# Row maxima of the first attention from four 64x64 matmul tiles, and exponentials of one chunk of keys at a time

## The chip, the cores and the metric

The kernel runs on one core of a Trainium2 chip. The time is the device time of one launch in microseconds (us); lower is better. The engines are named as in the profile: PE is TensorE's matmul side and PEld its weight loads, DVE is VectorE, ACT is ScalarE, POOL is GpSimd, SP is SyncE. PSUM has eight banks of 128 partitions by 512 f32 numbers; DVE and ACT read matmul results from there.

## The reference, cut to what matters

The input is a batch of two images with 256 channels and 64x64 pixels. The first layer (the change touches only this one) is group norm, then attention of 4 heads with 64 channels over all 4096 pixels, then a projection added to the input. Three more layers follow, unchanged.

```python
qkv = jnp.einsum('oc,bct->bot', w_qkv, xn) + b_qkv[None, :, None]
q, k, v = jnp.split(qkv_h, 3, axis=1)                  # (2*4, 64, 4096) each
w = jnp.einsum('bct,bcs->bts', q * scale, k * scale)   # 4096 x 4096 scores for each of 8 heads
w = jax.nn.softmax(w.astype(jnp.float32), axis=-1)
a = jnp.einsum('bts,bcs->bct', w, v).reshape(b, c, t)
h = jnp.einsum('oc,bct->bot', w_proj, a) + b_proj[None, :, None]
return (xf + h).reshape(b, c, *spatial)
```

The softmax divides out any number that is subtracted from a whole row of scores, so the number subtracted need not be the exact maximum; it only has to be near it.

## The kernel before

Scores are kept transposed: keys on the partitions, queries along the row. Work goes in **steps** `g = hh * 8 + tb`: 8 heads (2 images x 4) by 8 blocks of 512 queries, 64 steps. In a step all 4096 keys go by, as 32 chunks of 128 keys or 16 pairs of chunks (`NPAIR`), index `j`.

Queries and keys are stored split into a high and a low bf16 part. `q_hh` holds the high part of the queries twice (partitions 0 to 63 and 64 to 127). `k_hl` holds the low part of the keys in the first 64 partitions and the high part in the last 64, so one matmul over 128 rows gives high query times whole key. `q_lm` holds the row maxima (with minus sign) in rows of the first half and the low queries in the second half; `k_h1` holds rows of ones and zeros and the high keys. Scores of a chunk are `k_hl` by `q_hh` plus `k_h1` by `q_lm` (`scores`, L1532): that adds the rest of the product and subtracts the maximum at once. All of these are issued as two matmuls, one for each 64 output columns of the array (forms 128*64 in the profile), which run side by side.

The maxima for step g+1 are made during step g. A **unit** (`unit`, L1517) is 128 queries by 512 keys: two bf16 matmuls, `q_hh` by `k_hl`, into one PSUM bank, `mx[0]` or `mx[1]` in turn. DVE takes the maximum over the 512 keys (`unit_max`, L911), 32 units a step. A table (`UNITS_IN_SLOT`) says how many units stand in each pair's slot. When all are in, DVE combines them (`row_max`), PE turns them (`turn_max`, L1526), and ACT copies them into `q_lm` (`max_row`, L643). The next step can't start before that.

Pair j of a step: PE makes the scores of two chunks into one of two double banks `st[j % 2]`; ACT takes the exponential of 128x1024 scores in one instruction (L664) into `prob`, which has four pair buffers; PE multiplies the probabilities of pair j-1 with the values (`weighted_values`, L1545, f32) into `pvo`. POOL sums the probabilities of pairs 0 to 11 over the chunks, DVE those of pairs 12 to 15; both sums give the softmax's denominator.

Each step also makes one eighth of the next head's queries and keys (except in the last head): PE multiplies in slot 6 (`next_parts`, L1503), ACT writes the high parts in slot 7 (`high_parts`) and their second copies in slot 8 (`high_copies`), DVE the low parts in slot 8 (`low_parts`).

PE, ACT and DVE each run one list in program order; a wait in that list holds up all that stands behind it on that engine. The order of the lists is written out by hand in the three `step` functions. Ahead of step 0 stands `prepare_first`, which makes head 0's queries, keys and values and the maxima of step 0, in ten rounds. Ahead of heads 2, 4 and 6 the values of two heads are made in the four `st` banks (`values`).

Of the kernel before, what the change touches and what calls it, by code (L numbers as in the profile page):

```python
# [18 lines left out]
P = 128  # L19
# [3 lines left out]
TB = 512  # L23
# [15 lines left out]
UNITS = SUBS * NTB  # L39
UNITS_IN_SLOT = ((0, 2, 3, 2, 2, 2, 3, 3, 3, 3, 3, 3, 3, 0, 0, 0),  # L40
                 (0, 2, 3, 2, 2, 2, 5, 3, 2, 2, 3, 3, 3, 0, 0, 0))


def unit_slots(counts):

    slots, u = [], 0
    for n in counts:
        slots.append(list(range(u, u + n)))
        u += n
    assert u == UNITS  # L50
    return slots


SLOTS = [unit_slots(counts) for counts in UNITS_IN_SLOT]
LAST_UNIT_SLOT = 12
assert all(s[LAST_UNIT_SLOT] and not any(s[LAST_UNIT_SLOT + 1:]) for s in SLOTS)
# [5 lines left out]
PROJ_SLOT, HI_SLOTS, LO_SLOT = 6, (7, 8), 8  # L62
# [71 lines left out]
def build(nc, x, w_qkv_t, w_proj_t, vectors, w1_t, w_out_t, mlp_t, k_norm, rel_table, w2_qk, w2_v_t, w2_exp_t, out):  # L134
    ctx = ExitStack()
    with ctx:
# [68 lines left out]
        part_max = early([P, SUBS, NTB])  # L205
# [41 lines left out]
        def carve(n, *names, **sizes):  # L247
# [42 lines left out]
        bank = [st[0][:, 0, :], st[0][:, 1, :], st[1][:, 0, :], st[1][:, 1, :], mx[0][:, :], mx[1][:, :],  # L290
                pvo[:, :], misc[:, :]]

# [142 lines left out]
        def slots(hh, tb):  # L435
            return [[] for _ in range(NPAIR)] if last_step(hh, tb) else SLOTS[makes_next(hh)]

        def exps(g, j):
            return g * NPAIR + (j + 1)
# [80 lines left out]
        def _(pool):  # L520
# [54 lines left out]
            def sums(g):  # L575

                for j in range(1, POOL_PAIRS):
                    pool.wait_ge(exp_done, exps(g, j))
# [25 lines left out]
        def _(act):  # L604
            def attention_layer():
                def high_parts(hh, i, src):

                    q, k = slice(0, DH), slice(DH, P)
                    n = hh * NTB + i
                    act.wait_ge(qk_ready, n + 1)  # L610
                    for dst, half in ((q_hh[q, q_block(n)], q), (k_hl[k, hh % 2, i * TB:(i + 1) * TB], k)):
# [3 lines left out]
                def high_copies(hh, i):  # L615
                    q, k = slice(0, DH), slice(DH, P)
                    n, cols = hh * NTB + i, slice(i * TB, (i + 1) * TB)
                    act.wait_ge(hi_done, n * PARTS + 2)
                    for dst, src in ((q_hh[k, q_block(n)], q_hh[q, q_block(n)]),
                                     (k_h1[k, hh % 2, cols], k_hl[k, hh % 2, cols])):  # L620
                        act.activation(dst, src, ACT.Copy).then_inc(hi_done, 1)  # L621
# [6 lines left out]
                def prepare_first():  # L628
                    act.wait_ge(bv_ready, 1)
                    for i in range(NTB + V_LAG):  # L630
                        if i < NTB:
                            high_parts(0, i, st[i // 2 % 2][:, i % 2, :])
                            high_copies(0, i)
# [9 lines left out]
                def max_row(g):  # L643

                    act.wait_ge(max_turned, g + 1)
                    act.activation(q_lm[0:LO_ROW + 1, q_block(g)], misc[0:LO_ROW + 1, :], ACT.Copy)\  # L646
# [8 lines left out]
                def step(hh, tb):  # L655
                    g = hh * NTB + tb
                    for j in range(NPAIR):
                        act.wait_ge(st_ready, exps(g, j))
                        act.wait_ge(pv_done, g * NPAIR + (j + 1))
                        if j >= NBUF:  # L660
                            act.wait_ge(pool_sums, pool_summed(g, j - NBUF))
                        else:
                            act.wait_ge(dve_sums, g * DVE_PAIRS + (j + 1))
# [1262 lines left out]
```

## Time and profile before

| | |
|---|---|
| median of 3 runs | 3232.75 us (3230.24 to 3233.01) |
| the profiled execution | 3235.02 us |
| its span, first to last instruction | 3233.3 us |
| mean granted TensorE clock | 0.985 |
| PE busy | 3041.9 us, 94% |
| DVE busy | 2304.6 us, 71% |
| POOL busy | 1764.1 us, 55% |
| ACT busy | 1447.6 us, 45% |

The profile takes one execution. A row of a group of instructions gives the line of the kernel, the engine, the operation, what it writes and reads by name and shape, how many there are, their busy time in us and the mean of one in ns, and then how long the engine stood idle before them and for whom. Matmuls overlap, so the time that PE needs for a stream is read from the distance of the starts in the timeline, not from the duration of one. An f32 matmul of the program is two matmul instructions in the profile. All of the attention layer lies between some 40 us and 2640 us of the span.

### The profile page before, as it was taken

The numbers are of one execution on the slowest core, as the hardware profiler recorded it, in microseconds if no ns is written. First come the engines' busy times: TensorE is split into PE (matmuls) and PEld (weight loads), VectorE is DVE, ScalarE is ACT, GpSimd is POOL, SyncE is SP. The second block draws the span as 40 slices with busy tenths as digits, with TensorE's granted clock in tenths as the row PEclk, the third lists the DMA queues.
The fourth block names the chain that finished last, engine by engine and source line by source line (L and its number), as shares of the span: only waits on it lengthen the run. The fifth ranks groups of instructions, "written<-read, shape, count | busy, mean of one in ns | idle before, by whom it ended". The sixth has DMA issues, their size and how long they took to land.

```text
span 3233.3 us, 65845 instructions
## 1 busy us (share of the span) xinstructions
PE 3041.9 (94%) x27966; PEld 2120.1 (66%) x27966; DVE 2304.6 (71%) x3720; ACT 1447.6 (45%) x1719; POOL 1764.1 (55%) x838
## 2 busy tenths in 40 slices
PE   5999999999999999999999999999999969999994
PEld 3566777776777777576777777677788835555454
DVE  6788888877778878768788886788888752434454
ACT  2455555545555555345555554555545512222241
POOL 0577666766667777457766775677777840000000
PEclk9999999999999999999999999999999989999997
DMA  2000000000000000000000000000000040000002
GB/s 118 1 1 1 1 1 1 1 1 1 1 1 1 1 1 1 1 1 1 1 1 1 1 1 1 1 1 1 1 1 1 1 67 2 2 2 12 1 1 104
DMA packets 6643, 28.04 MB, mean 9 GB/s; under 512 B 864, under 2 KB 2272, under 8 KB 4320
## 3 DMA queue, kind: packets, MB, share of 16 engines
q1 hardware_dynamic: 6368, 24.00, 2.5%
q8 instruction: 219, 3.59, 0.5%
q14 instruction: 56, 0.46, 0.0%
HBM read 15.61 MB, written 8.39 MB: 7 GB/s over the span
## 4 chain that ended last, share of the span: by engine, by line
PE 81%; DVE 14%; issue 2%; ACT 1%; POOL 1%; ACTq 0%; POOLq 0%; DVEq 0%
PE st L1541 23%; PE pvo L1552 23%; PE mx L1522 12%; DVE arena L914 8%; PE misc L1512 3%; DVE arena L898 3%; PE st L1654 2%; PE mx L1654 2%; PE st L1673 2%; PE st L1570 2%; PE st L1741 2%; PE mx L1818 1%; PE st L1460 1%; PE mx L1779 1%; PE misc L1561 1%
## 5 line engine op out<-in xcount | busy, mean ns | idle before, releaser
L914 DVE TENSOR_REDUCE arena<-mx 128x1 f32<-128x512 f32 x2048 | 1348.3, 684 | 397.6 <-PE mx L1522 383.4
L585 POOL TENSOR_TENSOR arena<-arena 128x1024 f32<-128x1024 f32 x640 | 1509.1, 2358 | 165.7 <-ACT arena L664 118.8
L664 ACT ACTIVATE arena<-st 128x1024 f32<-128x1024 f32 x1024 | 1048.8, 1024 | 1162.8 <-PE st L1541 1150.6
L1552 PE MATMUL pvo<-arena 128*64 128x256 f32 x8192 | 1113.5, 380 | 5.7 <-ACT arena L664 5.6
L1541 PE MATMUL st<-arena 128*64 128x512 bf16 x8192 | 1117.0, 380 | 0.7 <-ACT arena L646 0.7
L1522 PE MATMUL mx<-arena 128*64 128x512 bf16 x4096 | 831.4, 383 | 45.2 <-DVE arena L914 41.6
L1552 PEld LDWEIGHTS pvo<-arena 128*64 128x64 f32 x8192 | 749.1, 137 | 164.1 <-ACT arena L664 9.9
L1541 PEld LDWEIGHTS st<-arena 128*64 128x64 bf16 x8192 | 641.2, 110 | 209.5 <-issue 2.2
L581 POOL TENSOR_TENSOR arena<-arena 128x1024 f32<-128x1024 f32 x64 | 150.8, 2355 | 686.8 <-ACT arena L664 686.8
L1522 PEld LDWEIGHTS mx<-arena 128*64 128x64 bf16 x4096 | 305.3, 109 | 309.2 <-DVE arena L914 218.6
L938 DVE TENSOR_TENSOR arena<-arena 128x1024 f32<-128x1024 f32 x128 | 159.7, 1248 | 70.3 <-ACT arena L664 69.6
L600 POOL IOTA arena<- 128x256 f32 x1 | 0.3, 346 | 371.6 <-DVE X L1230 371.6
L952 DVE RECIPROCAL misc<-misc 128x128 f32<-128x128 f32 x128 | 121.9, 954 | 2.7 <-PE misc L1561 2.7
L1512 PE MATMUL misc<-X,arena 128*64 128x512 f32 x448 | 122.3, 592 | 0.0
L934 DVE TENSOR_TENSOR arena<-arena 128x1024 f32<-128x1024 f32 x64 | 81.4, 1272 | 55.4 <-ACT arena L664 55.2
L1654 PE MATMUL mx<-arena 32*32 32x512 f32 x1152 | 83.7, 647 | 29.8 <-POOL arena L553 14.4
L898 DVE SCALAR_TENSOR_TENSOR arena<-misc,arena 64x512 bf16<-64x512 f32 x112 | 84.0, 750 | 3.6
L588 POOL TENSOR_TENSOR arena<-arena 128x512 f32<-128x512 f32 x64 | 82.2, 1284 | 5.0
L1654 PE MATMUL pvo<-arena 32*32 32x512 f32 x576 | 83.3, 649 | 0.0
L1654 PE MATMUL misc<-arena 32*32 32x512 f32 x576 | 82.7, 648 | 0.0
L621 ACT ACTIVATE arena<-arena 64x512 bf16<-64x512 bf16 x128 | 80.3, 628 | 3.2
L1654 PE MATMUL st<-arena 32*32 32x512 f32 x2304 | 81.5, 598 | 0.0
(257 smaller groups left out, 2026.0 us busy)
## 6 DMA issues: line engine op xcount, KB each, us to landing
X<-in_x SPq DMA_DIRECT2D x8, 1024.0 KB, 12.5
out<-X SPq DMA_DIRECT2D x8, 1024.0 KB, 9.2
arena<-in_rel_table SPq DMA_DIRECT2D x8, 364.5 KB, 16.4
arena<-in_w_qkv_t SPq DMA_DIRECT2D x1, 768.0 KB, 11.8
arena<-in_w_t SPq DMA_DIRECT2D x2, 288.0 KB, 4.3
arena<-in_w_t SPq DMA_DIRECT2D x1, 384.0 KB, 3.6
arena<-in_w_t SPq DMA_DIRECT2D x2, 192.0 KB, 4.3
arena<-in_w_proj_t SPq DMA_DIRECT2D x1, 256.0 KB, 12.0
```

The costliest lines, as they stand in the source:

```text
L581: pool.tensor_tensor(acc_pool[:, :, :], prob[:, 0, :, :], prob[:, 1, :, :], ALU.add).then_inc(pool_sums, 2)
L585: pool.tensor_tensor(acc_pool[:, :, :], acc_pool[:, :, :], prob[:, j % NBUF, :, :], ALU.add).then_inc(pool_sums, 1)
L664: act.activation(prob[:, j % NBUF, :, :], st[j % 2][:, :, :], ACT.Exp, scale=SCALE0).then_inc(exp_done, 1)
L898: dve.scalar_tensor_tensor(dst, src[half, :], b_qk[half, hh // NH, hh % NH:hh % NH + 1], hi, ALU.add, ALU.subtract).then_inc(lo_done, 1)
L914: dve.tensor_reduce(part_max[:, u % SUBS, u // SUBS:u // SUBS + 1], mx[u % 2][:, :], AX.X, ALU.max).then_inc(mx_free, 1)
L938: dve.tensor_tensor(acc_dve[:, :, :], acc_dve[:, :, :], prob[:, j % NBUF, :, :], ALU.add).then_inc(dve_sums, 1)
L952: dve.reciprocal(inv[:, cols], misc[:, cols]).then_inc(inv_ready, 1)
L1512: last = pe.matmul(misc[cols, :], w_head[:, k, cols], X[:, hh // NH, k, tb * TB:(tb + 1) * TB], start=(k == 0), stop=(k == KT - 1))
L1522: last = pe.matmul(mx[u % 2][half * DH:(half + 1) * DH, :], q_hh[:, q_block(g, u % SUBS * P + half * DH, DH)], k_hl[:, hh % 2, u // SUBS * ...
L1541: last = pe.matmul(st[j % 2][half * DH:(half + 1) * DH, c, :], k_side[:, par, first_key:first_key + DH], q_side[:, q_block(g)], start=(k_s ...
L1552: last = pe.matmul(pvo[half * DH:(half + 1) * DH, 0:QB], v_sb[:, 2 * j + c, h * DH:(h + 1) * DH], prob[:, j % NBUF, c, half * QB:(half + 1 ...
L1654: last = pe.matmul(part[to:to + QR, :], diag[n % 2][src, k, t, :], H[src, k, i * ROWS + dy:(i + 1) * ROWS + dy, dx:dx + IMG], start=(t == ...
```

## The change

The maxima are now made from the high parts alone: high query by high key, a product over 64 rows. The array is used as four 64x64 tiles: tile rows 0 to 63 take keys of one block of 512, tile rows 64 to 127 those of the next block, each with two column halves. A unit is now 128 queries by 1024 keys, four matmuls into the two banks of `mx[u % 2]`, and one DVE maximum over 1024. A step has 16 units, in eight **visits** of two units each (`VISITS`), at chunks 2, 6, 10, 13, 14, 18, 21 and 24.

For that the high keys must also lie in partitions 0 to 63, so the halves of `q_lm` and `k_h1` are swapped. `mx` now has four banks, so `st` has two: one bank for one chunk. `scores`, the exponential and `weighted_values` go by chunk instead of by pair: PE waits in `scores(g, c)` for the exponential of chunk c-2, and takes the probabilities of chunk c-2 behind it. ACT's four writes of high parts stand one each behind the exponentials of chunks 15, 16, 17 and 18. Both reciprocals stand in DVE's slot 3 instead of 3 and 4. In `prepare_first` the units of step 0 all use `mx[0]`, one at a time, since the banks of `mx[1]` take head 0's queries and keys.

```diff
-UNITS = SUBS * NTB
+UNITS = SUBS * NTB // 2
+VISIT_UNITS = 2
+VISITS = {2: 0, 6: 1, 10: 2, 13: 3, 14: 4, 18: 5, 21: 6, 24: 7}
+CHUNK = 2 * NPAIR
-PROJ_SLOT, HI_SLOTS, LO_SLOT = 6, (7, 8), 8
+PROJ_SLOT, HI_CHUNKS, LO_SLOT = 6, (15, 16, 17, 18), 8
...
-        st = [ctx.enter_context(nc.psum_tensor(f"st{i}", [P, 2, TB], F32)) for i in range(2)]
-        mx = [ctx.enter_context(nc.psum_tensor(f"mx{i}", [P, TB], F32)) for i in range(2)]
+        st = ctx.enter_context(nc.psum_tensor("st", [P, 2, TB], F32))
+        mx = [ctx.enter_context(nc.psum_tensor(f"mx{i}", [P, 2, TB], F32)) for i in range(2)]
...
+        first_bank = [bank[0], bank[1], bank[4], bank[5]]
...
+        def mx_of(g, u):
+            return mx[u % 2 if g > 0 else 0]
...
-                    for j in range(NPAIR):
-                        act.wait_ge(st_ready, exps(g, j))
-                        act.wait_ge(pv_done, g * NPAIR + (j + 1))
...
-                        act.activation(prob[:, j % NBUF, :, :], st[j % 2][:, :, :], ACT.Exp,
+                    for c in range(CHUNK):
+                        j = c // 2
+                        act.wait_ge(st_ready, exps(g, c))
+                        if c % 2 == 0:
+                            act.wait_ge(pv_done, g * NPAIR + (j + 1))
...
+                        act.activation(prob[:, j % NBUF, c % 2, :], st[:, c % 2, :], ACT.Exp,
                                        scale=SCALE0).then_inc(exp_done, 1)
...
-                        if makes_next(hh) and j == HI_SLOTS[0]:
-                            high_parts(hh + 1, tb, misc[:, :])
-                        if makes_next(hh) and j == HI_SLOTS[1]:
-                            high_copies(hh + 1, tb)
+                        if makes_next(hh) and c in HI_CHUNKS:
+                            high_part(hh + 1, tb, misc[:, :], HI_CHUNKS.index(c))
...
                 def unit_max(g, u):
                     dve.wait_ge(mx_ready, g * UNITS + (u + 1))
-                    dve.tensor_reduce(part_max[:, u % SUBS, u // SUBS:u // SUBS + 1], mx[u % 2][:, :], AX.X,
-                                      ALU.max).then_inc(mx_free, 1)
+                    dve.tensor_reduce(part_max[:, u % SUBS, u // SUBS:u // SUBS + 1],
+                                      mx_of(g, u)[:, :, :].rearrange("p r n -> p (r n)"), AX.X, ALU.max).then_inc(mx_free, 1)
...
                 def unit(g, u):
 
-                    hh = g // NTB
-                    pe.wait_ge(mx_free, g * UNITS + (u + 1))
+                    hh, s, key_blocks = g // NTB, u % SUBS, u // SUBS
+                    pe.wait_ge(mx_free, g * UNITS + (u + 1 if g > 0 else u + 2))
                     for half in range(2):
-                        last = pe.matmul(mx[u % 2][half * DH:(half + 1) * DH, :],
-                                         q_hh[:, q_block(g, u % SUBS * P + half * DH, DH)],
-                                         k_hl[:, hh % 2, u // SUBS * TB:(u // SUBS + 1) * TB], start=True, stop=True)
+                        for r, k_hi in enumerate((k_h1, k_hl)):
+                            rows, first = slice(r * DH, (r + 1) * DH), (2 * key_blocks + r) * TB
+                            last = pe.matmul(mx_of(g, u)[half * DH:(half + 1) * DH, r, :],
+                                             q_hh[rows, q_block(g, s * P + half * DH, DH)],
+                                             k_hi[rows, hh % 2, first:first + TB], start=True, stop=True,
+                                             tile_position=(r * DH, half * DH))
                     last.then_inc(mx_ready, 1)
...
-                def scores(g, j):
+                def scores(g, c):
 
                     par = g // NTB % 2
...
+                    if g > 0 or c >= 2:
+                        pe.wait_ge(exp_done, exps(g, c - 2))
+                    for k_side, q_side in ((k_hl, q_hh), (k_h1, q_lm)):
+                        for half in range(2):
+                            first_key = c * P + half * DH
+                            last = pe.matmul(st[half * DH:(half + 1) * DH, c % 2, :],
+                                             k_side[:, par, first_key:first_key + DH], q_side[:, q_block(g)],
+                                             start=(k_side is k_hl), stop=(k_side is k_h1))
                     last.then_inc(st_ready, 1)
...
+                    for c in range(CHUNK):
+                        if v_first and c < 2:
+                            pe.wait_ge(v_copied, hh // V_HEADS * NTB + (c + 5))
+                        scores(g, c)
+                        if c != 2 * PROJ_SLOT + 1:
+                            visit(c)
+                        if c < 2 and tail and not v_first:
+                            weighted_values(g - 1, CHUNK - 2 + c)
+                        if c == 2:
+                            pe.wait_ge(o_copied, g + 1)
+                        if c >= 2:
+                            weighted_values(g, c - 2)
+                        if tail and c == 2 * SUM_SLOT + 1:
+                            spread_total(g - 1)
+                        if c == 2 * PROJ_SLOT + 1:
+                            visit(c)
+                            if makes_next(hh):
+                                for k in range(KT):
+                                    next_parts(hh + 1, tb, k)
```

How the lists change is seen in three places. The first is PE's list in a step, from the scores of pair 6 to behind those of pair 7. `L1541` (after: `L1540`) are scores, `L1552` (after: `L1550`) the weighted values, `L1522` (after: `L1519`) the units, `L1512` (after: `L1507`) the next head's queries and keys; `x2` counts matmuls of the program. Before:

```order
L1541 MATMUL st<-arena 64x512 x8
L1522 MATMUL mx<-arena 64x512 x2
L1552 MATMUL pvo<-arena 64x256 x4
L1512 MATMUL misc<-X,arena 64x512 x2
L1522 MATMUL mx<-arena 64x512 x2
L1512 MATMUL misc<-X,arena 64x512 x2
L1522 MATMUL mx<-arena 64x512 x6
L1541 MATMUL st<-arena 64x512 x8
L1522 MATMUL mx<-arena 64x512 x2
L1552 MATMUL pvo<-arena 64x256 x4
```

And now, from chunk 12 to chunk 15:

```order
L1540 MATMUL st<-arena 64x512 x4
L1550 MATMUL pvo<-arena 64x256 x2
L1540 MATMUL st<-arena 64x512 x4
L1550 MATMUL pvo<-arena 64x256 x2
L1519 MATMUL mx<-arena 64x512 x8
L1507 MATMUL misc<-X,arena 64x512 x4
L1540 MATMUL st<-arena 64x512 x4
L1519 MATMUL mx<-arena 64x512 x8
L1550 MATMUL pvo<-arena 64x256 x2
L1540 MATMUL st<-arena 64x512 x4
```

Units stood between all parts of the list, one or two at a time; now eight matmuls (two units) stand together, eight times a step, behind scores (at chunk 13 behind the weighted values).

The second place is ACT's list in a step, around the high parts (`L612` and `L621`, after: `L611` and `L617`) among the exponentials (`L664`, after: `L662`). Before:

```order
L664 ACTIVATE arena<-st 128x1024 x7
L612 ACTIVATE arena<-misc,arena 64x512 x2
L664 ACTIVATE arena<-st 128x1024
L621 ACTIVATE arena<-arena 64x512 x2
L664 ACTIVATE arena<-st 128x1024 x6
```

And now:

```order
L662 ACTIVATE arena<-st 128x512 x14
L611 ACTIVATE arena<-misc,arena 64x512
L662 ACTIVATE arena<-st 128x512
L611 ACTIVATE arena<-misc,arena 64x512
L662 ACTIVATE arena<-st 128x512
L617 ACTIVATE arena<-arena 64x512
L662 ACTIVATE arena<-st 128x512
L617 ACTIVATE arena<-arena 64x512
L662 ACTIVATE arena<-st 128x512 x11
```

The four writes stood two and two behind exponentials of 1024; now each stands behind one of 512.

The third place is PE's list in `prepare_first`, one round of ten; `L1477` (after: `L1473`) makes head 0's queries and keys, `L1460` (after: `L1456`) its values. Before:

```order
L1477 MATMUL st<-X,arena 128x512 x2
L1522 MATMUL mx<-arena 64x512 x2
L1460 MATMUL pvo<-arena,X 128x128 x4
L1522 MATMUL mx<-arena 64x512 x2
L1460 MATMUL pvo<-arena,X 128x128 x4
L1522 MATMUL mx<-arena 64x512 x4
```

And now, one of eleven rounds:

```order
L1473 MATMUL st<-X,arena 128x512 x2
L1456 MATMUL pvo<-arena,X 128x128 x8
L1519 MATMUL mx<-arena 64x512 x8
```

Of the eight in the last row, four are this round's second unit and four the next round's first; they follow each other into the same two banks.

## Rows read from the trace of the kernel before

**Rows 1.** The page, part 1 (busy time) and part 2 (PE in 40 slices).

```profile
PE 3041.9 (94%) x27966; PEld 2120.1 (66%) x27966; DVE 2304.6 (71%) x3720; ACT 1447.6 (45%) x1719; POOL 1764.1 (55%) x838
PE   5999999999999999999999999999999969999994
```

**Rows 2.** Timeline of ACT (start, length, engine, line): the one L646 of each step.

```profile
404.54 0.59 ACT L646 ACTIVATE arena<-misc 33x512 bf16<-33x512 f32 x1
...
442.97 0.59 ACT L646 ACTIVATE arena<-misc 33x512 bf16<-33x512 f32 x1
...
1002.56 0.59 ACT L646 ACTIVATE arena<-misc 33x512 bf16<-33x512 f32 x1
...
1040.48 0.59 ACT L646 ACTIVATE arena<-misc 33x512 bf16<-33x512 f32 x1
...
2426.93 0.59 ACT L646 ACTIVATE arena<-misc 33x512 bf16<-33x512 f32 x1
...
2462.12 0.59 ACT L646 ACTIVATE arena<-misc 33x512 bf16<-33x512 f32 x1
```

**Rows 3.** Timeline of PE, ACT and DVE inside a step of head 1.

```profile
463.16 1.03 PE L1541 MATMUL st<-arena 128*64 128x512 bf16 x8
...
464.02 0.38 PE L1522 MATMUL mx<-arena 128*64 128x512 bf16 x2
...
464.23 1.02 ACT L664 ACTIVATE arena<-st 128x1024 f32<-128x1024 f32 x1 [4.26 <-PE st L1541]
464.24 1.03 PE L1552 MATMUL pvo<-arena 128*64 128x256 f32 x8
464.45 0.69 DVE L914 TENSOR_REDUCE arena<-mx 128x1 f32<-128x512 f32 x1 [0.39 <-PE mx L1522]
...
465.10 0.60 PE L1522 MATMUL mx<-arena 128*64 128x512 bf16 x4
465.19 0.11 PEld L1522 LDWEIGHTS mx<-arena 128*64 128x64 bf16 x2 [0.19 <-DVE arena L914]
```

**Rows 4.** The page, part 5: costliest groups, with idle time before them.

```profile
L914 DVE TENSOR_REDUCE arena<-mx 128x1 f32<-128x512 f32 x2048 | 1348.3, 684 | 397.6 <-PE mx L1522 383.4
L585 POOL TENSOR_TENSOR arena<-arena 128x1024 f32<-128x1024 f32 x640 | 1509.1, 2358 | 165.7 <-ACT arena L664 118.8
...
L1512 PE MATMUL misc<-X,arena 128*64 128x512 f32 x448 | 122.3, 592 | 0.0
```

**Rows 5.** Waits of PE's weight loads: for whom, us in total, times, longest.

```profile
PEld mx L1522 <- DVE arena L914: 218.6, 648, 1.9
```

**Rows 6.** Timeline of PE in `prepare_first`, from one round to the next.

```profile
60.23 0.62 PE L1522 MATMUL mx<-arena 128*64 128x512 bf16 x4
60.79 1.98 PE L1477 MATMUL st<-X,arena 128*128 128x512 f32 x4
62.70 0.41 PE L1522 MATMUL mx<-arena 128*64 128x512 bf16 x2
63.04 1.16 PE L1460 MATMUL pvo<-arena,X 128*128 128x128 f32 x8
...
66.10 1.13 PE L1477 MATMUL st<-X,arena 128*128 128x512 f32 x2
```

**Rows 7.** Timeline of PE in a later layer: matmuls over 64 rows, then over 128.

```profile
2759.50 1.13 PE L1724 MATMUL st<-arena 64*128 64x512 f32 x4
2760.56 0.70 PE L1729 MATMUL pvo<-arena 128*128 128x512 f32 x1
```

**Rows 8.** Busy time of the 32x32 matmuls of L1654, 10 us: PE (instructions), PEld, granted clock.

```profile
2690.00:2700.00 10.00, 10.00 (x334) 9.02 (x314) 1.00 0.02 5
```

**Rows 9.** Groups of ACT by shape: busy us, mean ns of one, idle before.

```profile
L612 ACT ACTIVATE arena<-misc,arena 64x512 bf16<-64x512 f32 x112 | 76.4, 682 | 2.8
...
L625 ACT ACTIVATE arena<-st 128x512 f32<-128x512 f32 x24 | 14.3, 597 | 58.9 <-PE st L1460 58.9
```

**Rows 10.** Timeline of DVE: the same operation on 1024 and on 512 numbers.

```profile
444.90 1.23 DVE L938 TENSOR_TENSOR arena<-arena 128x1024 f32<-128x1024 f32 x1 [0.72 <-ACT arena L664]
...
446.16 0.69 DVE L944 TENSOR_TENSOR arena<-arena 128x512 f32<-128x512 f32 x1
```

More of the change, by code:

```diff
@@ L38 @@
 SUBS = TB // P
-UNITS = SUBS * NTB
[L40 to L56, printed above, removed]
+UNITS = SUBS * NTB // 2
+VISIT_UNITS = 2
+VISITS = {2: 0, 6: 1, 10: 2, 13: 3, 14: 4, 18: 5, 21: 6, 24: 7}
+assert len(VISITS) * VISIT_UNITS == UNITS
+CHUNK = 2 * NPAIR
+LAST_UNIT_SLOT = max(VISITS) // 2
 TURN_SLOT = LAST_UNIT_SLOT + 2
@@ L433, in last_step, with visit_of, first_units, exps @@
             return hh == HEADS - 1 and tb == NTB - 1
[L435 to L439, printed above, removed]
+        def visit_of(hh, tb, c):
+            if last_step(hh, tb) or c not in VISITS:
+                return ()
+            return range(VISITS[c] * VISIT_UNITS, (VISITS[c] + 1) * VISIT_UNITS)
+        def first_units(i):
+            at = (i - 3) * VISIT_UNITS
+            return range(at, at + VISIT_UNITS) if 0 <= at < UNITS else ()
+        def exps(g, c):
+            return g * CHUNK + (c + 1)
         def pvs(g, j):
@@ L631, in prepare_first @@
                         if i < NTB:
-                            high_parts(0, i, st[i // 2 % 2][:, i % 2, :])
-                            high_copies(0, i)
+                            for part in range(PARTS):
+                                high_part(0, i, first_bank[i % 4], part)
                         if i >= V_LAG:
@@ L1466, in prepare_first @@
                     pe.wait_ge(head_w_ready, 1)
-                    for i in range(NTB + max(LAG, V_LAG)):
+                    for i in range(NTB + LAG + 1):
                         makes_v = V_LAG <= i < NTB + V_LAG
-                        units = range((i - LAG) * SUBS, (i - LAG + 1) * SUBS) if LAG <= i < NTB + LAG else ()
+                        units = first_units(i)
                         if units:
-                            parts_done(i - LAG + 1)
+                            parts_done(min(i - 1, NTB))
                             unit(0, units[0])
@@ L1487, in prepare_first @@
                                 pe.wait_ge(pair_w_ready, 1)
-                            make_values(0, i - V_LAG, pvo, (lambda: unit(0, units[2])) if units else None)
-                        for u in units[3 if makes_v else 2:]:
+                            make_values(0, i - V_LAG, pvo)
+                        for u in units[1:]:
                             unit(0, u)
@@ L1546, in weighted_values @@
-                def weighted_values(g, j):
-                    h = g // NTB % V_HEADS
-                    pe.wait_ge(exp_done, exps(g, j))
-                    for c in range(2):
-                        for half in range(2):
-                            last = pe.matmul(pvo[half * DH:(half + 1) * DH, 0:QB], v_sb[:, 2 * j + c, h * DH:(h + 1) * DH],
-                                             prob[:, j % NBUF, c, half * QB:(half + 1) * QB],
-                                             start=(j == 0 and c == 0), stop=(j == NPAIR - 1 and c == 1))
-                    last.then_inc(pv_done, 1)
+                    if g > 0 or c >= 2:
+                        pe.wait_ge(exp_done, exps(g, c - 2))
@@ new lines, in weighted_values @@
+                def weighted_values(g, c):
+                    h, j = g // NTB % V_HEADS, c // 2
+                    pe.wait_ge(exp_done, exps(g, c))
+                    for half in range(2):
+                        last = pe.matmul(pvo[half * DH:(half + 1) * DH, 0:QB], v_sb[:, c, h * DH:(h + 1) * DH],
+                                         prob[:, j % NBUF, c % 2, half * QB:(half + 1) * QB],
+                                         start=(c == 0), stop=(c == CHUNK - 1))
+                    if c % 2 == 1:
+                        last.then_inc(pv_done, 1)
@@ L1578, in step, with visit @@
                     pe.wait_ge(max_row_ready, g + 1)
[L1579 to L1598 removed]
+                    def visit(c):
+                        for u in visit_of(hh, tb, c):
+                            if c == min(VISITS) and v_first:
+                                pe.wait_ge(v_copied, (hh // V_HEADS + 1) * NTB)
+                            if tb == NTB - 1 and u == 0:
+                                parts_done((hh + 1) * NTB + NTB - 1)
+                            if tb == NTB - 1 and u == UNITS - SUBS:
+                                parts_done((hh + 1) * NTB + NTB)
+                            unit(g + 1, u)
```

122 lines of the change are left out of this document (44 added, 78 removed).

## The prediction

> **What bounds the kernel now.** I read the page first. PE is busy for 94% and nothing else is above 71% [rows 1]. Such a share alone proves nothing, so I looked at the distance of one step from the next, by the one instruction that ACT runs once a step, and compared it with the time that PE's stream needs. The distance is 38.43 us in heads 0, 1, 4 and 5 (442.97 - 404.54), 37.92 in heads 2, 3 and 6, and 35.19 in head 7, which makes no next head [rows 2]. The stream is read from starts: eight score matmuls take 464.02 - 463.16 = 0.86 us, a unit 0.22, eight instructions of weighted values 465.10 - 464.24 = 0.86 [rows 3]. So two matmuls side by side take 0.215. A step has 16 x (0.86 + 0.86) = 27.5 us of scores and values, 32 x 0.215 = 6.9 of units, and small things (denominator, turned maxima) of some 0.65: 35.05, against 35.19 measured in head 7. PE waits for nothing there. The other heads add L1512, 448 / 56 = 8 instructions a step [rows 4]; each is 512 f32 columns, twice those of the values, so 8 x 0.215 = 1.7, and PE's own need is 36.9. What is left is waiting: 1.5 us a step in the heads at 38.43, 1.0 in those at 37.92. The waits are those of units for DVE's maximum, 218.6 us on the weight loads, part of it hidden by running matmuls [rows 5]. The bound is PE's stream, then the handshake between units and DVE.
>
> **The units.** They go from 32 x 0.215 to 16 units of four matmuls. The question is whether four 64x64 tiles run side by side. Matmuls over 64 rows exist in a later layer: four f32 instructions of 512 columns, alternating between the two row halves, take 2760.56 - 2759.50 = 1.06 us, where one after another they would need 4 x 0.43 = 1.72 [rows 7]. The 32x32 form shows the same in both directions: 334 instructions of 0.43 us in 10 us are 14 at a time, 30 ns apart [rows 8]; a unit needs one every 54 ns. So a unit of 1024 keys costs 0.215, and 3.44 us a step go.
>
> **The change of tile shape.** Scores and values use 128 rows and 64 columns, the units now 64 and 64, so each visit changes shape twice. Before it never changed within a step, but in the start-up it did. Two units and the way out take 60.79 - 60.23 = 0.56, of which 0.43 is stream: 0.13 for the change. One unit: 0.34 - 0.215 = 0.125. Out of f32 matmuls it is more: 62.70 - 60.79 = 1.91 against 4 x 0.43, so 0.19 [rows 6], and 1.06 - 0.86 = 0.20 for the matmuls over 64 rows [rows 7]. Here 15 of the 16 changes of a step leave a bf16 matmul; I take 0.13. Four weights must be loaded before all four tiles run, at about 30 ns each [rows 8]; I add 0.04 a visit. A visit costs 0.43 + 0.30, and eight add 2.4 us a step. Bounds: 2 x 0.125 = 0.25 a visit (2.0 a step; nothing below that is in the rows), and 2 x 0.20 + 0.1 = 0.5 (4.0 a step).
>
> The Trainium skill speaks against this part of the change: "TensorEngine Tiling (Array Packing)", section Tiling Modes, says that changing the mode, not just the tile, drains the TensorE. The trace agrees, with the 0.13 to 0.20 us above; the page gives no figure. Taken without the drain, from the page's promise of up to four independent tiles alone, the step would be 2.4 us shorter than in my sum; no row of the start-up supports that.
>
> **Scores and exponentials by the chunk.** An exponential over 512 is not in the trace, but a 128x512 copy from PSUM is: 0.60 us [rows 9], and the one over 1024 takes 1.02. I take 0.60 (bounds: half of 1.02, 0.51, and the 0.68 of the slowest 512 form). ACT starts 0.21 us after the score stream ends (464.23 against 464.02), and an engine that waits goes on 0.05 after what it waits for ended (465.19 against 464.45 + 0.69) [rows 3]. Let scores(c) start at t. Its exponential ends at t + 0.43 + 0.21 + 0.60 = 1.24, and scores(c+2) may start at 1.29. PE has values, scores and values in between and comes there at 4 x 0.43 = 1.72. Slack 0.43 in every chunk, 0.73 more with a visit. ACT needs 0.60 for each 0.86 of PE: it is no bound, but an extra 0.68 on ACT eats the slack, and ACT regains only 0.26 a chunk.
>
> The place where it happens is chunks 15 to 18. With t the start of scores(15) the first two parts at 0.68 and the two copies, which no row here shows, at 0.65: exp(15) ends at 1.24, first part 1.95, exp(16) 2.55, second part 3.26, exp(17) 3.86, third 4.5, exp(18) 5.1, fourth 5.8, exp(19) 6.4. PE would start scores(18) at 2.59 (waits 0.0), scores(20), with the visit at 18, at 5.05 (waits 0.1 for exp(18)), scores(21) at 6.05 (waits 0.4 for exp(19)). From then on ACT catches up under the visit of 21. Sum 0.5 us a step. ACT's `max_row` behind chunk 29 delays exp(30) by 0.35, inside the slack; `copy_out` (256 wide) too. Behind the waiting scores stand all of PE's matmuls, so these 0.5 us count in full.
>
> **DVE and POOL.** A maximum over 1024: DVE's sum takes 0.69 over 512 and 1.23 over 1024 [rows 10], so 0.54 for 512 more, and 0.684 + 0.54 = 1.22 here, 19.5 a step against 1348.3 / 64 = 21.1 [rows 4]. A unit's buffer comes free two units later, so a visit needs the previous visit's maxima, which take 2 x 1.22 behind 0.56. Visits stand three or four chunks apart (2.6 to 3.4 us and their own 0.73); 13 and 14 are one chunk apart, but the next head's 1.72 and one set of scores lie between: 0.73 + 1.72 + 0.43 = 2.9 against 1.8 for the first unit and 3.05 against 3.1 for the second. That is just hidden. DVE's list is behind in one place: the low parts wait for ACT's second part (t + 3.3 now), take 1.5, and the maxima of visit 18 stand behind them; the second of them ends at about t + 7.2, and the second unit of visit 21 waits some 0.15. I put 0.65 for all waits of a step with a next head (bounds 0.2 and 1.5, the latter what it is now), none in head 7. POOL's eleven sums and a half-size one take 11 x 2.36 + 1.3 = 27.2 us [rows 4] in a step of 36: they still fit, and keep four pairs behind.
>
> **The start-up.** Now a round is 66.10 - 60.79 = 5.31 us and PE's only limit [rows 6]. After, rounds with units lose two changes of shape and half the unit stream, but both of a round's units use one buffer: the first unit of a round stands straight behind the last of the round before and waits for its maximum, 0.21 + 1.22 + 0.05 = 1.5 us. Five rounds at about 6.1, three at the end of 3.4 to 4.2, instead of eight at about 5: from both I get 5 us more (bounds 0 and 10).
>
> **Sum.** PE's need with a next head: 36.9 - 3.44 + 2.4 = 35.85; with waits 36.5. 32 steps gain 38.43 - 36.5 = 1.9, together 61; 24 gain 1.4, together 34; seven of head 7 gain 35.19 - (35.19 - 3.44 + 2.4) = 1.0, together 7; the last step has no units. 102 less 5 is 97 us. The profiled execution took 3235.0 us (span 3233.3 and 1.7 around it), so 3138; the median of the runs is 2.3 below it, so 3136.
>
> **Rivals.** (B) *The changes of shape cost what they do behind f32.* Two times 0.20 and 0.06 make 0.46 a visit, 1.3 us a step more: 63 x 1.3 = 82, time 3218 if every wait stays, 3185 as part of the waits hides under longer visits (up to the 0.65 a step). Against it: every unit that the trace shows as source costs 0.13. (C) *The waits vanish.* 0.2 instead of 0.65 and 0.25 a visit: 0.85 us a step less, 3085. ACT's copies would have to run 0.1 to 0.2 faster each; no row says so. (D) *Slower: the two row tiles of a unit don't run side by side in bf16*, each 64x64 pair taking the 0.215 of before. A visit is then 0.86 + 0.30, a step 36.9 + 2.4 + 0.65 = 39.95: 32 x 1.5 + 24 x 2.0 + 7 x 2.4 + 5 = 118 more, 3351. It turns slower once four matmuls take over 0.32 instead of 0.215. Rows 7 and 8 speak against it. (E) *Slower: the score loop paces PE.* If the way from a chunk's scores over its exponential back to PE takes over 1.72 instead of 1.29, each chunk without a visit waits; 0.3 over that, in some 10 pairs of chunks a step, is 3.0 us a step on top of 36.5: 63 x 3.0 = 189, 3325. No row shows such a delay.
>
> **How the numbers follow.** Forecast 0.60, B 0.15, C 0.12, D 0.06, E 0.05, nothing gained or lost 0.02. Faster by over 0.2% (6.5 us, about what can be told from no change) holds the first three and part of none: 0.87; within 0.2% 0.03; slower 0.10. The range goes from C's 3085 to a little above B's 3185: waits of 0.9 and 0.40 a visit give a step of 37.6, some 3205.
>
> **What would show it.** The distance of ACT's instruction of max_row falls to 36.5 and 34.1 (head 7). A visit's eight matmuls start 0.55 to 0.6 before the values behind them, and 0.13 later than the end of the score stream. The exponential takes 0.60, the maximum 1.22. Waits of scores for ACT stand at chunks 20 and 21 only, some 0.5 us. The forecast is wrong if score matmuls wait for ACT all through the step, if a visit takes over 1.0, or if units still wait over 0.3 us a step for DVE.

## The result, and the profile after

The changed kernel takes 3122.41 us (median of 4 runs, 3120.5 to 3125.7) against 3232.14 us on the same chip: ratio 0.966, 95% interval 0.965 to 0.968. It is faster by 110 us. I had said 3136, with 3080 to 3205 as the range. Its profiled execution has a span of 3118.8 us, 114.5 less than before.

The page of the kernel after, its busy times and the groups that answer to those of before [rows 1, 4]:

```profile
PE 2946.5 (94%) x27966; PEld 1605.1 (51%) x27966; DVE 2200.9 (71%) x2696; ACT 1599.8 (51%) x2743; POOL 1766.7 (57%) x838
...
L662 ACT ACTIVATE arena<-st 128x512 f32<-128x512 f32 x2048 | 1213.4, 596 | 895.8 <-PE st L1540 877.3
L583 POOL TENSOR_TENSOR arena<-arena 128x1024 f32<-128x1024 f32 x640 | 1510.7, 2360 | 89.7 <-ACT arena L662 47.2
L910 DVE TENSOR_REDUCE arena<-mx 128x1 f32<-128x1024 f32 x1024 | 1201.7, 1215 | 274.1 <-PE mx L1519 265.5
```

The shares tell nothing of the gain: PE is at 94% as before, in a shorter span. The two forms that the old trace did not have came out at the estimates: 0.596 us for the exponential over 512 (0.60) and 1.215 us for the maximum over 1024 (1.22). PE has as many instructions as before; the units are as many matmuls, each over half the rows, four at a time.

The distance of two steps, from ACT's timeline as in [rows 2], for a step of head 1 and one of head 7:

```profile
428.55 0.59 ACT L642 ACTIVATE arena<-misc 33x512 bf16<-33x512 f32 x1
...
464.70 0.59 ACT L642 ACTIVATE arena<-misc 33x512 bf16<-33x512 f32 x1
...
2315.05 0.59 ACT L642 ACTIVATE arena<-misc 33x512 bf16<-33x512 f32 x1
...
2350.50 0.59 ACT L642 ACTIVATE arena<-misc 33x512 bf16<-33x512 f32 x1
```

36.15 us with a next head (forecast 36.5), now the same in heads 0 to 6. But 35.45 in head 7, where I forecast 34.1 and the kernel before had 35.19: that part became slower.

Where the 114.5 us of the span come from, by these distances: 32 x 2.28 = 73 in heads 0, 1, 4 and 5; 24 x 1.76 = 42 in heads 2, 3 and 6; 3 more around the group norm of the second image in head 2 (one step there took 38.90 in this execution and 40.58 in `after_again`, so this term is known to some 2 us); head 7 costs 2 and the start-up 6; the rest, some 4, is behind the attention layer in code that is the same, mostly in PE's issue waits at the start of the second layer's convolution, which differ from execution to execution.

Rows of PE and its weight loads in one step after: the visit at chunk 13 behind f32 values, two waits around the visit at chunk 21, then the visit at chunk 24, which meets no wait:

```profile
444.27 0.60 PE L1550 MATMUL pvo<-arena 128*64 128x256 f32 x4
...
444.80 0.63 PE L1519 MATMUL mx<-arena 64*64 64x512 bf16 x8
...
454.92 0.14 PEld L1540 LDWEIGHTS st<-arena 128*64 128x64 bf16 x4 [0.54 <-ACT arena L662]
...
454.92 0.62 PE L1540 MATMUL st<-arena 128*64 128x512 bf16 x4
...
455.84 0.11 PEld L1519 LDWEIGHTS mx<-arena 64*64 64x64 bf16 x4 [0.26 <-DVE arena L910]
...
458.39 0.60 PE L1540 MATMUL st<-arena 128*64 128x512 bf16 x4
...
458.92 0.63 PE L1519 MATMUL mx<-arena 64*64 64x512 bf16 x8
...
459.48 0.65 PE L1550 MATMUL pvo<-arena 128*64 128x256 f32 x4
...
459.96 0.60 PE L1540 MATMUL st<-arena 128*64 128x512 bf16 x4
```

The last visit is the price list: scores start to units 0.53 (0.43 of stream, 0.10 to change shape), units to values 0.56 (0.43 and 0.13), values to the next scores 0.48 (0.43 and 0.05). Together 0.28 us a visit beside its stream; the forecast had 0.30. That eight matmuls of 512 columns need 0.43 us and not 0.86 or 1.72 shows four at a time. The rows at 454.92 and 455.84 are waits that are left: the scores of chunk 21 for the exponential of chunk 19, and the second unit of visit 21 for a maximum. By the distances of PE's starts they cost 0.25 and 0.15 us; the scores of chunk 20 lose another 0.07. At the first visit of a step (chunk 2) the units start 0.66 behind the scores and not 0.53 (432.32 - 431.66); the profile names no releaser for these 0.13 us, they are there in e2, e3 and e4 too, but not in e1, whose units keep the shape, and their cause stays open. With them a step pays 8 x 0.28 + 0.13 = 2.37 us for its changes of shape. The visit behind f32 values starts 0.53 after them too (444.80 - 444.27), so 0.10 late as behind scores.

### The profile page after: what moved, and what is told of

Read it like the earlier page. It is cut to its first block, busy times and chain, and to the rows that moved or that the text cites. A ratio compares the mean times of both kernels' runs of the same rounds, so it can differ in the third digit from the quotient of the medians.

```text
span 3118.8 us, 65914 instructions
## 1 busy us (share of the span) xinstructions
PE 2946.5 (94%) x27966; PEld 1605.1 (51%) x27966; DVE 2200.9 (71%) x2696; ACT 1599.8 (51%) x2743; POOL 1766.7 (57%) x838
## 4 chain that ended last, share of the span: by engine, by line
PE 82%; ACT 6%; POOL 5%; DVE 4%; issue 3%; POOLq 0%; ACTq 0%; DVEq 0%
PE pvo L1550 25%; PE st L1540 25%; PE mx L1519 8%; POOL arena L583 4%; PE misc L1507 3%; PE mx L1653 3%; ACT arena L662 3%; ACT arena L617 2%; PE mx L1817 1%; PE st L1653 1%; DVE arena L910 1%; PE mx L1778 1%; PE st L1672 1%; PE mx L1672 1%; PE st L1569 1%
## 5 line engine op out<-in xcount | busy, mean ns | idle before, releaser
L662 ACT ACTIVATE arena<-st 128x512 f32<-128x512 f32 x2048 | 1213.4, 596 | 895.8 <-PE st L1540 877.3
L910 DVE TENSOR_REDUCE arena<-mx 128x1 f32<-128x1024 f32 x1024 | 1201.7, 1215 | 274.1 <-PE mx L1519 265.5
L1550 PE MATMUL pvo<-arena 128*64 128x256 f32 x8192 | 1285.6, 385 | 1.5 <-ACT arena L662 1.4
L1540 PE MATMUL st<-arena 128*64 128x512 bf16 x8192 | 1276.7, 380 | 9.3 <-ACT arena L662 4.1
L1550 PEld LDWEIGHTS pvo<-arena 128*64 128x64 f32 x8192 | 597.9, 136 | 406.2 <-issue 132.7
L1540 PEld LDWEIGHTS st<-arena 128*64 128x64 bf16 x8192 | 502.7, 110 | 380.0 <-ACT arena L662 70.9
L1519 PE MATMUL mx<-arena 64*64 64x512 bf16 x4096 | 333.2, 391 | 22.3 <-DVE arena L910 22.3
L1519 PEld LDWEIGHTS mx<-arena 64*64 64x64 bf16 x4096 | 80.1, 104 | 249.3 <-issue 177.7
L1653 PE MATMUL mx<-arena 32*32 32x512 f32 x2304 | 153.5, 615 | 27.0 <-POOL arena L551 14.4
L1653 PEld LDWEIGHTS mx<-arena 32*32 32x32 f32 x2304 | 83.8, 104 | 61.0 <-issue 33.1
L1507 PE MATMUL misc<-X,arena 128*64 128x512 f32 x448 | 108.5, 605 | 0.0
L617 ACT ACTIVATE arena<-arena 64x512 bf16<-64x512 bf16 x128 | 80.4, 628 | 3.3
```

Source lines behind the costliest of these rows:

```text
L617: act.activation(dst, hi, ACT.Copy).then_inc(hi_done, 1)
L662: act.activation(prob[:, j % NBUF, c % 2, :], st[:, c % 2, :], ACT.Exp, scale=SCALE0).then_inc(exp_done, 1)
L910: dve.tensor_reduce(part_max[:, u % SUBS, u // SUBS:u // SUBS + 1], mx_of(g, u)[:, :, :].rearrange("p r n -> p (r n)"), AX.X, ALU.max).the ...
L1507: last = pe.matmul(misc[cols, :], w_head[:, k, cols], X[:, hh // NH, k, tb * TB:(tb + 1) * TB], start=(k == 0), stop=(k == KT - 1))
L1519: last = pe.matmul(mx_of(g, u)[half * DH:(half + 1) * DH, r, :], q_hh[rows, q_block(g, s * P + half * DH, DH)], k_hi[rows, hh % 2, first:f ...
L1540: last = pe.matmul(st[half * DH:(half + 1) * DH, c % 2, :], k_side[:, par, first_key:first_key + DH], q_side[:, q_block(g)], start=(k_side ...
```

## The experiments

e1 to e4 ran on one chip, where the kernel before takes 3229.9 us, e5 to e7 on another, where it takes 3232.0. A step is compared with a step of another run by the distance of ACT's max_row.

**e1: the units over all 128 rows again.** Visits, merged maxima and exponentials by the chunk stay; only the tiles go.

```diff
-                        for r, k_hi in enumerate((k_h1, k_hl)):
-                            rows, first = slice(r * DH, (r + 1) * DH), (2 * key_blocks + r) * TB
+                        for r in range(2):
+                            first = (2 * key_blocks + r) * TB
                             last = pe.matmul(mx_of(g, u)[half * DH:(half + 1) * DH, r, :],
-                                             q_hh[rows, q_block(g, s * P + half * DH, DH)],
-                                             k_hi[rows, hh % 2, first:first + TB], start=True, stop=True,
-                                             tile_position=(r * DH, half * DH))
+                                             q_hh[:, q_block(g, s * P + half * DH, DH)],
+                                             k_hl[:, hh % 2, first:first + TB], start=True, stop=True)
```

> The changed kernel, but a unit of 128 queries by 1024 keys is made by four matmuls over all 128 rows (high query by whole key, two column halves side by side), as before; visits, merged maxima and exponentials by the chunk stay. Theory: the four tiles running side by side save 0.43 us a unit pair of visits, 3.44 us a step, and the two changes of tile shape cost 0.28 us a visit, 2.24 a step, so the distance of two steps goes from 36.15 to 37.3 us (heads with a next head), fewer waits taken off, and the time to about 3185. The larger rest of the gain (38.43 to 37.3) would then be the handshake between PE and DVE, which the grouping into visits mended. Rival 1: the whole gain is that of the tiles; then the step returns to 38 us and the time to over 3220. Rival 2: the tiles give nothing net (changes of shape eat them); then the step stays at 36.2 us and the time at 3122.

Measured: 3188.5 us (ratio to before 0.987, 0.985 to 0.988). A visit in its timeline of PE:

```profile
454.08 1.16 PE L1519 MATMUL mx<-arena 128*64 128x512 bf16 x8
454.94 0.73 PE L1549 MATMUL pvo<-arena 128*64 128x256 f32 x4
```

ACT's timeline, one step of head 1:

```profile
441.47 0.59 ACT L642 ACTIVATE arena<-misc 33x512 bf16<-33x512 f32 x1
...
478.63 0.59 ACT L642 ACTIVATE arena<-misc 33x512 bf16<-33x512 f32 x1
```

The visit takes 0.86 and nothing for a change of shape. The step is 37.16 us (theory 37.3, first rival 38, second 36.2). Both rivals fall: of the 2.28 us that a step of heads 0 and 1 gained, 1.01 belong to the tiles and 1.27 to all that the change did beside them: visits, merged maxima and exponentials by the chunk, which no run separates. Of the whole 110 us, some 66 to 68 are the tiles' (3188.5 - 3122; or 110 less the 41 that e1 gains on its chip). In head 7 e1's step is 36.55, against 35.19 before: there what stands beside the tiles costs 1.36 us.

**e2: sixteen visits of one unit.** The start-up keeps two units a round.

```diff
-VISIT_UNITS = 2
-VISITS = {2: 0, 6: 1, 10: 2, 13: 3, 14: 4, 18: 5, 21: 6, 24: 7}
+VISIT_UNITS = 1
+FIRST_UNITS = 2
+VISITS = {c: n for n, c in enumerate((2, 4, 6, 8, 10, 11, 13, 14, 15, 16, 18, 19, 20, 21, 22, 24))}
...
```

> The changed kernel, with one unit a visit and sixteen visits a step instead of two and eight (chunks 2, 4, 6, 8, 10, 11, 13, 14, 15, 16, 18 to 22, 24). Nothing else changes: same matmuls, same maxima. Theory: each visit pays for two changes of tile shape, 0.11 us in, 0.12 out and 0.05 until the weight loads have caught up, 0.28 together; eight more are 2.2 us a step: 36.15 becomes 38.2 to 38.4 in heads with a next head, less what single units save in waits for maxima (up to 0.3), and the time goes from 3122 to about 3245. Rival: a change of shape costs next to nothing and the 0.11 and 0.12 are the start of a new kind of instruction; then the step stays within 0.5 us of 36.15 and the time below 3155.

Measured: 3223.7 us (0.998, 0.997 to 0.999). PE's timeline around one visit of head 7:

```profile
2386.36 0.60 PE L1541 MATMUL st<-arena 128*64 128x512 bf16 x4
2386.89 0.41 PE L1520 MATMUL mx<-arena 64*64 64x512 bf16 x4
2387.23 0.65 PE L1551 MATMUL pvo<-arena 128*64 128x256 f32 x4
2387.71 0.60 PE L1541 MATMUL st<-arena 128*64 128x512 bf16 x4
```

ACT's timeline, one step of head 1 and one of head 7:

```profile
443.87 0.59 ACT L643 ACTIVATE arena<-misc 33x512 bf16<-33x512 f32 x1
...
481.72 0.59 ACT L643 ACTIVATE arena<-misc 33x512 bf16<-33x512 f32 x1
...
2378.24 0.59 ACT L643 ACTIVATE arena<-misc 33x512 bf16<-33x512 f32 x1
...
2414.34 0.59 ACT L643 ACTIVATE arena<-misc 33x512 bf16<-33x512 f32 x1
```

With one unit the price is the same: 0.10 in, 0.125 out (0.34 - 0.215), 0.05 behind. Head 7 takes 36.10, 1.97 us more than the 34.13 of e3, where PE still loses 0.20 at one visit (rows under e3) that it does not lose here. So eight more visits cost 2.17, 0.27 each, and agree with the price list. The other heads take 37.85, 1.70 more than after. Eight visits at 0.28 are 2.24, and the waits of some 0.5 us around chunks 20 and 21 are gone from e2's timeline. I had expected 38.2 to 38.4 and 3245 us, since I put this relief at 0.3 at most and had not counted that in head 7 PE's own waits go too: its step became only 0.65 longer. The rival (no price) falls, and e1 shows that the price is that of the shape: there the units stand in the same places, without a change of shape, and start without delay. Almost the whole gain of the change, some 100 of 110 us, hangs on two units sharing one change of shape.

**e3: head 7's visits spread.** `LAST_VISITS` holds where no next head is made.

```diff
+LAST_VISITS = {2: 0, 6: 1, 9: 2, 12: 3, 15: 4, 18: 5, 21: 6, 24: 7}
...
-            if last_step(hh, tb) or c not in VISITS:
+            visits = VISITS if makes_next(hh) else LAST_VISITS
+            if last_step(hh, tb) or c not in visits:
                 return ()
-            return range(VISITS[c] * VISIT_UNITS, (VISITS[c] + 1) * VISIT_UNITS)
+            return range(visits[c] * VISIT_UNITS, (visits[c] + 1) * VISIT_UNITS)
```

It came from these rows of head 7 in the kernel after, DVE's maxima of visits 13 and 14 and PE's two waits:

```profile
2331.77 4.62 DVE L910 TENSOR_REDUCE arena<-mx 128x1 f32<-128x1024 f32 x4 [1.37 <-PE mx L1519]
...
2333.05 0.41 PE L1519 MATMUL mx<-arena 64*64 64x512 bf16 x4 [0.56 <-DVE arena L910]
...
2334.18 0.41 PE L1519 MATMUL mx<-arena 64*64 64x512 bf16 x4 [0.72 <-DVE arena L910]
```

> The changed kernel, with visits in head 7 alone (no next head's queries and keys there) at chunks 2, 6, 9, 12, 15, 18, 21, 24 instead of 2, 6, 10, 13, 14, 18, 21, 24. Theory: head 7 went from 35.19 to 35.45 us a step instead of down, because visit 14 follows visit 13 by one chunk and the 1.77 us of next parts between them is missing, so both its units wait for the maxima of visit 13 (0.56 and 0.72 us in the trace). Spread out, the step is PE's need alone, 35.19 - 3.44 + 2.24 = 34.0 us, 10 us less over seven steps, time about 3112. Rival: POOL's sums, 27.2 us a step plus waits, or the exponentials pace head 7; then the step stays at 35.4 and the waits move elsewhere.

Measured: 3113.1 us (0.964, 0.962 to 0.965). Its steps in head 7:

```profile
2276.90 0.59 ACT L644 ACTIVATE arena<-misc 33x512 bf16<-33x512 f32 x1
...
2311.03 0.59 ACT L644 ACTIVATE arena<-misc 33x512 bf16<-33x512 f32 x1
```

34.13, and 9 us less in all, as the theory said (34.0 and 10); POOL paces nothing there, so the rival falls. One wait is left, in PE's timeline at the visit of chunk 10:

```profile
2288.57 0.83 PE L1521 MATMUL mx<-arena 64*64 64x512 bf16 x8
...
2289.33 0.65 PE L1552 MATMUL pvo<-arena 128*64 128x256 f32 x4
```

The values start 0.76 behind the units and not 0.56.

**e4: the high parts where ACT stands idle.**

```diff
-PROJ_SLOT, HI_CHUNKS, LO_SLOT = 6, (15, 16, 17, 18), 8
+PROJ_SLOT, HI_CHUNKS, LO_SLOT = 6, (14, 15, 18, 20), 8
```

> The changed kernel, with ACT's four writes of high parts behind the exponentials of chunks 14, 15, 18 and 20 instead of 15, 16, 17 and 18. Theory: the waits of scores 18 to 20 for ACT (0.07, 0.25 and the 0.16 of values at 21) come from four extra instructions in a row; put where ACT stands idle they go, and DVE's low parts come 0.9 us earlier, so that visit 21 no longer waits for visit 18's maxima. The distance of steps goes from 36.15 to about 35.6 us; in the last step of each head PE now waits about 0.6 us at visit 21 for the fourth part. Time about 3098. Rival: the waits only move, because another thing (score banks, probability buffers that POOL frees) is as late; then the step stays above 36.0.

Measured: 3100.8 us (0.960, 0.958 to 0.962). ACT's timeline, one step of head 1:

```profile
424.33 0.59 ACT L642 ACTIVATE arena<-misc 33x512 bf16<-33x512 f32 x1
...
460.02 0.59 ACT L642 ACTIVATE arena<-misc 33x512 bf16<-33x512 f32 x1
```

The same view, behind the next head's products (chunk 14, first high part, chunk 15):

```profile
443.55 0.60 ACT L662 ACTIVATE arena<-st 128x512 f32<-128x512 f32 x1 [2.69 <-PE st L1540]
...
444.18 0.68 ACT L611 ACTIVATE arena<-misc,arena 64x512 bf16<-64x512 f32 x1
...
445.12 0.60 ACT L662 ACTIVATE arena<-st 128x512 f32<-128x512 f32 x1 [0.26 <-PE st L1540]
```

35.69 against 36.15: 0.46 of the some 0.5 us that PE waited at chunks 20 and 21 are gone, and the last step of each head is 0.55 longer, as said (0.6). The first write now fills idle time: ACT still waits 0.26 us for the scores of chunk 15 behind it. The rival (waits only move) falls.

**e5: a start-up with both unit buffers.** The units of step 0 use `mx[0]` and `mx[1]` in turn.

```diff
-        first_bank = [bank[0], bank[1], bank[4], bank[5]]
+        first_bank = [bank[0], bank[1]]
...
-            return mx[u % 2 if g > 0 else 0]
+            return mx[u % 2]
...
-                    pe.wait_ge(mx_free, g * UNITS + (u + 1 if g > 0 else u + 2))
+                    pe.wait_ge(mx_free, g * UNITS + (u + 1))
...
-                            if i >= 4:
-                                pe.wait_ge(lo_done, (i - 3) * 2)
+                            if i >= 2:
+                                pe.wait_ge(lo_done, (i - 1) * 2)
...
```

In the kernel after, PE's rows between two rounds were:

```profile
69.88 0.41 PE L1519 MATMUL mx<-arena 64*64 64x512 bf16 x4
71.71 0.41 PE L1519 MATMUL mx<-arena 64*64 64x512 bf16 x4 [1.42 <-DVE arena L910]
72.05 1.98 PE L1473 MATMUL st<-X,arena 128*128 128x512 f32 x4
```

> The changed kernel, with the start-up alone changed: head 0's queries and keys use two banks (the score banks) in turn instead of four, so that the units of step 0 can use mx[0] and mx[1] in turn as in all other steps. Theory: in the start-up PE waits nine times some 1.4 us for the maximum of the unit just before, since all units of step 0 share one buffer; with two buffers these 12.9 us fall away except at the end, where five units in a row are paced by DVE's 1.22 us each. The first max_row goes from 102.7 to about 94 us, the time from 3122 to about 3113. Rival: with two banks for queries and keys the low parts on DVE, which stand behind the maxima, come too late for the bank's next use, and the start stays above 101 us.

Measured: 3113.0 us (0.963, 0.961 to 0.965). The same place:

```profile
64.01 0.63 PE L1519 MATMUL mx<-arena 64*64 64x512 bf16 x8
64.57 1.98 PE L1473 MATMUL st<-X,arena 128*128 128x512 f32 x4
```

And ACT's first max_row in its timeline:

```profile
92.96 0.59 ACT L642 ACTIVATE arena<-misc 33x512 bf16<-33x512 f32 x1 [7.17 <-PE misc L1528]
```

The first max_row stands at 92.96 instead of 102.96 us: 10 us where 9 were expected, and the bank rival falls. Of these 10 the time shows 8.4 (3121.4 - 3113.0, `after_again` beside it on the same chip); in the profiled executions some 3 us were lost again behind the attention layer, in code that is the same.

**e6: all three together**, with the fourth high part behind chunk 19.

```diff
-PROJ_SLOT, HI_CHUNKS, LO_SLOT = 6, (15, 16, 17, 18), 8
+PROJ_SLOT, HI_CHUNKS, LO_SLOT = 6, (14, 15, 18, 19), 8
```

> The changed kernel with three changes together: head 7's visits spread out (chunks 2, 6, 9, 12, 15, 18, 21, 24), the two-buffer start-up, and the four high parts behind chunks 14, 15, 18 and 19 (20 before in the run that moved them; 19 so that the fourth part is there when visit 21 of a head's last step asks for it). Theory: the waits are in different places of the list and add up: 9.7 us in head 7, 21.6 from the high parts and 3.9 more because the seven last steps of a head no longer take 0.55 us longer, some 9 from the start. Step 35.7 us in all heads with a next head, 34.1 in head 7, time about 3080 (3074 to 3088). Rival: the fourth part at chunk 19 makes scores wait for ACT again, 0.2 us in each of 56 steps, and the time is 3090 or more.

Measured: 3077.9 us (0.952, 0.951 to 0.954), 44 us below the changed kernel and 154 below the one before. The step is 485.04 - 449.35 = 35.69, now in the last step of each head too:

```profile
449.35 0.59 ACT L644 ACTIVATE arena<-misc 33x512 bf16<-33x512 f32 x1
...
485.04 0.59 ACT L644 ACTIVATE arena<-misc 33x512 bf16<-33x512 f32 x1
```

The gains add up: 9 (e3), 22 (e4), 8 (e5) and 4 (the 0.55 that the last steps of seven heads lost in e4) are 43, and 43.5 were measured (3121.4 - 3077.9). That is what waits of one engine at different places of its list do.

**e7: the kernel before, with DVE's maxima over half of each unit.** The maxima leave out half of the keys.

```diff
-                    dve.tensor_reduce(part_max[:, u % SUBS, u // SUBS:u // SUBS + 1], mx[u % 2][:, :], AX.X,
+                    dve.tensor_reduce(part_max[:, u % SUBS, u // SUBS:u // SUBS + 1], mx[u % 2][:, 0:TB // 2], AX.X,
```

> The kernel before, in which DVE takes each unit's maximum over the first 256 of its 512 keys only (the other half of the keys is left out of the row maxima); nothing else is changed. Theory: in the kernel before PE waited 1.5 us a step (heads 0, 1, 4, 5) and 1.0 us (2, 3, 6) for maxima of 0.68 us each; with maxima of 0.42 us these waits go and the step is PE's own need, 36.9 us in all heads with a next head, 35.2 in head 7 as before. Time about 3160. Rival: the waits are not for DVE's speed but for the way to DVE and back or for ACT; then the step stays over 37.5 us and the time over 3195.

Measured: 3186.5 us (0.985, 0.984 to 0.987). One step of head 1 in ACT's timeline:

```profile
431.53 0.59 ACT L646 ACTIVATE arena<-misc 33x512 bf16<-33x512 f32 x1
...
468.93 0.59 ACT L646 ACTIVATE arena<-misc 33x512 bf16<-33x512 f32 x1
```

And in PE's timeline the place where it still waited, slot 6:

```profile
450.18 0.73 PE L1522 MATMUL mx<-arena 128*64 128x512 bf16 x4
451.22 0.41 PE L1522 MATMUL mx<-arena 128*64 128x512 bf16 x2 [0.31 <-DVE arena L914]
```

37.40 in all heads with a next one: between the theory (36.9, 3160) and the rival (over 37.5, 3195), and the time missed. DVE's pace was 1.03 of the 1.53 us that I had put to it in heads 0, 1, 4 and 5, and 0.51 of 1.0 in the others. The other 0.5 us stay with maxima of half the length. In slot 6 three units follow each other with two buffers, and the third starts 451.22 - 450.18 = 1.04 us behind the first two, whose stream needs 0.43: PE loses 0.6 us at this one place. (The streams of a step with a next head add up to 35.05 + 1.72 = 36.8, and 36.8 + 0.6 is the step; the 36.9 was 0.1 too much.) That visits of two units, one for each buffer, mend it fits e1, whose step with whole rows is 37.16, 0.4 above those 36.8; but e1 has the merged maxima and the exponentials by the chunk as well, so this is argued and not shown.

**The changed kernel again** beside e5 to e7.

> The changed kernel once more, word for word, beside the others on one chip: 3122 us, step 36.15 us, so that the differences of the other runs are read against the same chip.

Measured: 3121.4 us (0.966, 0.964 to 0.967), with the step at 36.15.

## Why the prediction was right, and where it was not

*What bounds the kernel.* PE's stream and behind it the handshake for maxima: e7 shows the handshake: 1.0 us of DVE's pace, and 0.5 that stay with faster maxima, where three units stand in a row.

*The units, -3.44 us a step.* Four 64x64 tiles run side by side; rival D, the slower case, asked for 0.86 us a visit, and the trace has 0.43. Reading this off 32x32 matmuls in f32 and 64-row matmuls of another layer [rows 7, 8] was enough.

*The change of shape, +2.4.* 0.28 us a visit in the trace, 2.2 a step (2.37 with the 0.13 at the first visit), and 0.27 for each further visit in e2. Rival B had said that a source in f32 costs 0.20. The visit at chunk 13 stands behind f32 values and begins 0.10 late like the others. So the 0.19 of the start-up [rows 6] is not of f32 as such; it was seen only with matmuls over the whole 128x128 array and with 64x128 tiles, and what makes it longer there I have not tested. My 0.04 for the first four weights is not seen at the entry. Instead 0.05 appears behind the exit, until the weights are loaded ahead again: in PEld's rows the weights of the units at 458.92 and of the values at 459.48 are loaded from 458.92 and 459.47 on, those of the scores at 459.96 again 0.2 ahead.

The rule of the Trainium skill that I weighed, that a new tiling mode drains the array ("TensorEngine Tiling (Array Packing)", section Tiling Modes), agrees with these runs, in which a change costs 0.10 to 0.13 us; they show the delay and not what the array does in it. This price decided how large the gain was, and e2 shows that twice as many changes eat it.

*Waits, +0.65.* They were some 0.5, of which e4 takes 0.46 away, at the chunks that I had worked out: the scores of 20 and 21 for the exponentials of 18 and 19 (0.07 and 0.25 us; I had put 0.1 and 0.4), and visit 21 for visit 18's maxima (0.15, as put). PE's own need was some 0.15 less than my 35.85: I had started from the 35.19 measured in head 7 and not from the 35.05 of the streams, while the changes of shape cost 2.37 against 2.4. So the step came to 36.15 and not 36.5: 0.35 x 56 = 20 us better than forecast.

*Head 7, where a step of mine failed.* "None in head 7" was wrong. I had computed that the next head's 1.72 us between visits 13 and 14 just hide two maxima, and did not ask what happens in the one head that lacks them. PE waits 0.56 and 0.72 us a step there, well over the 0.3 that I had named as a sign of being wrong; head 7 became 0.26 slower than before instead of 1.0 faster, 9 us in all, which e3 gives back. These 9 us and the 20 of the other heads have opposite signs, so the time that I forecast is nearer to the measured one than its terms are: in part that is luck.

*The start-up, +5.* It was +6.3, from the mechanism named, at 1.4 us a wait; e5 takes 10 away, so the single buffer hid a gain of 4.

*Rival C* (3085, waits vanish): it did not happen by itself, but e6 goes below it by moving three things.

*Rival E*, the score loop: in chunks without extra work PE never waited for an exponential, as the slack of 0.43 us said.

## What to carry to other kernels

Four small tiles side by side halved the stream of the units here, but each visit to another tile shape cost 0.28 us there and back, more than the 0.215 of a unit: put as much work of one shape together as the buffers allow, here two units for two buffers. When one engine's list is the bound, look for every place where it waits and ask whether the instruction that it waits for could stand where its own engine is idle; such gains add up. And where a wait is hidden by work that only some iterations have, price the iterations without it apart.

## What the runs showed of the hardware that I had not expected

Behind a change of tile shape the stream stays 0.05 us late for one more group of four matmuls (0.48 for 0.43), at one unit a visit as at two. And the price of the change did not depend on f32 or bf16 in front of it: 0.10 us behind both scores and values in these runs, while the start-up has 0.19 behind its 128x128 matmuls.
